# Two reordered stretches of a fused decoder layer: the passes from attention to convolution, and the operand blocks of the first feed-forward unit

## The chip, the cores and the metric

One Trainium2 chip, of which the kernel uses one core. The metric is device time in microseconds (us) of one execution. A core has TensorE (PE in the tables; PEld is its weight load), VectorE (DVE), ScalarE (ACT), GpSimd (POOL) and SyncE (SP), which here only issues transfers. Each engine works through its own queue in order, and they wait for each other by counting semaphores.

## The reference, cut to what matters

Eight sequences of 256 rows and 512 columns pass a pre-norm layer of three residual steps:

```
x = x + attention(layernorm(x))        # 16 heads of 32, rotary on a 128-wide compressed input, softmax over 256 keys
x = x + mixing(layernorm(x), ctx)      # kv[j,i] = v[i]*ctx[j]; causal FFT convolution with k along the 512 columns,
                                       # plus kv*skip, then summed over i with weights ctx[i]  (32 groups of 8 rows)
x = x + ffn(layernorm(x))              # gate, up (512 -> 4096), tanh-GELU(gate)*up, down (4096 -> 512); 4-bit weights with scales
```

## The kernel before

Every float32 product is made of three float16 products: each operand is split into a high half (ScalarE copies it to float16) and a low half (the rest, made by VectorE or GpSimd), and TensorE sums high·high, high·low and low·high.

**Attention** (0 to 336 us of the span) is a software pipeline of steps m, one per head (128 heads). Each engine's queue is written by a loop over m, and the class `Schedule` says in which step a batch's other work stands: `PRO` before the batch's heads, `EPI` behind them, `EPI_END` for the last batch but one (batch 6): the transposes oT and the projection wo of its attention output, the transposes vT of its normed rows and its skip product sk, for row tiles 0 and 1. The steps work one behind the other: ScalarE makes the exponentials and their high half, GpSimd their low half (line 371), TensorE the weighted values (line 503), VectorE divides four heads at a time (`divide`, lines 841 and 842).

**The passage** from attention to mixing (336 to 367.5) treats the last batch by hand: `last_oT`, `last_wo` on TensorE, `last_add`, `last_norm`, `last_skip_term` on VectorE, and the first passes of the mixing: `pairs_of_others(g)` makes the products of pass g for batches 0 to 6 (line 1285, four of 128x448), `low_of_others(g)` their low half (line 1269, on GpSimd), `pairs_of_last` and `low_of_last` those of batch 7. `weights.bits`, `values` and `scaled` (lines 1054 to 1065) decode the feed-forward weights, a third of a unit at a time, on VectorE.

**Mixing** (367.5 to 582) has 32 passes. In a pass TensorE does 30 matmuls of 512 columns (`convolve`, line 1247), VectorE makes the pairs of three passes ahead (`pairs`, line 1285), weighs the result (`weigh`, line 1323) and sums it (`sums`, line 1312); ScalarE makes the high half of the pairs and GpSimd the low half (`low`, line 1276).

**Feed-forward** (582 to the end) has 16 units of 256 hidden columns; a unit is four pairs (blocks tb of 512 rows). Gate and up of a pair are one 2x2 block product by Strassen's scheme in Winograd's form: seven products (line 1542) from seven forms of the input, B11, B21, B22 (plain) and T1, T3, T2, T4 (sums made by GpSimd, `x_sums`). VectorE adds the products up (line 1815). In the first unit these forms are still made: TensorE transposes them (`transposes`, line 1528), ScalarE takes the high half (`x_high`, line 1681), VectorE the low one (`x_low`, line 1811), always in the order of one counter that runs through the four blocks. `early_pair(tb)` makes all seven forms of the block tb+1 between the products of tb, and `down_by_tiles` is the down product of the pair before (line 1549, tiles of 6 matmuls).

The layer norm of the third step is made in quarters of four tiles: `totals`, `centred_squares` and `normed_block` on ScalarE, `minus_means`, `variances_of_squares` and `shifts` on VectorE, `reciprocals` on GpSimd.

## Time and profile before

| what | us |
|---|---|
| median of 3 runs | 1574.6 |
| lowest and highest | 1573.29 and 1577.96 |
| the profiled execution | 1575.47 |
| its span in the profile | 1573.7 |
| busy: PE, DVE, ACT, POOL | 1433.5, 1401.8, 574.4, 465.0 |

The profile is of one execution. Busy time is the time in which an engine works on an instruction; PEclk is the granted TensorE clock as a share of 2.4 GHz. A line in a row is a line of the kernel before. A row of the timeline may merge several equal instructions (x4), and its bracket gives the idle time of the engine just before them and what ended it.

### The profile page before, as it was taken

The page shows a single profiled execution, that of the slowest core. Times are in us where ns is not written, and L with a number is a line of the kernel's source. Part 1 is how long each engine was busy: PE and PEld are TensorE (multiplying, and loading weights), DVE is VectorE, ACT ScalarE, POOL GpSimd, SP SyncE. Part 2 cuts the span into 40 slices and gives each one's busy share as a digit, 9 for nine tenths or more (in the row PEclk, how much of TensorE's full clock was granted, in tenths as well). Part 3 has the DMA queues.
Part 4 walks back from the last instruction along what each step waited for, and adds up shares of the span by engine and source line. Part 5 has one row for each costly group of instructions (what it writes and reads, how often), then busy time and mean ns, then how long its engine had stood idle before and what let it go on. Part 6 is the DMA issues. An engine that isn't in the chain of part 4 may idle for free.

```text
span 1573.7 us, 27213 instructions
## 1 busy us (share of the span) xinstructions
PE 1433.5 (91%) x10976; PEld 979.3 (62%) x10976; DVE 1401.8 (89%) x2018; ACT 574.4 (36%) x912; POOL 465.0 (30%) x358
## 2 busy tenths in 40 slices
PE   4678788869899985889999999999999999999998
PEld 2556556533344445557777777777777777777775
DVE  5788898779999997689999999999999999999975
ACT  3666667742222226432322222222232232232221
POOL 3555566655566643401001011110100100100100
PEclk8899999979999998999999999999999999999999
DMA  7477653311111110000000010010100000000002
GB/s 259 138 191 192 176 146 97 101 54 41 33 40 41 41 40 11 18 28 28 28 28 28 28 36 20 28 41 15 40 27 28 28 27 28 27 28 28 1 1 108
DMA packets 69205, 90.40 MB, mean 57 GB/s; under 512 B 5684, under 2 KB 38964, under 8 KB 68568
## 3 DMA queue, kind: packets, MB, share of 16 engines
q1 hardware_dynamic: 61680, 69.77, 14.4%
q10 hardware_dynamic: 7400, 18.89, 4.6%
q8 instruction: 87, 1.43, 0.4%
q14 instruction: 38, 0.31, 0.1%
HBM read 61.31 MB, written 27.26 MB: 56 GB/s over the span
## 4 chain that ended last, share of the span: by engine, by line
PE 56%; DVE 4%; issue 1%; ACT 1%; POOL 0%; DVEq 0%; ACTq 0%; POOLq 0%
PE ff_p_down L1549 20%; PE ff_p_a L1542 10%; PE ff_p_b L1542 10%; PE ff_p_c L1542 10%; PE ff_p_xT L1542 5%; DVE residual L1804 1%; DVE ff_gate_up L1815 1%; DVE ctx_transposed L1811 1%; DVE residual L1788 0%; DVE ff_gate_up L1852 0%; DVE ff_w_lo L1458 0%; DVE ff_stats L1115 0%; DVE ff_w_lo L1460 0%; DVE ctx_transposed L1857 0%; ACT ff_xn L1165 0%
## 5 line engine op out<-in xcount | busy, mean ns | idle before, releaser
L1704 ACT ACTIVATE ff_gate_up<-ff_gate_up 128x512 f32<-128x512 f32 x128 | 80.7, 630 | 496.4 <-DVE ff_gate_up L1815 496.4
L1078 POOL TENSOR_TENSOR weight_sums<-weights 128x256 f32<-128x256 f32 x32 | 29.5, 922 | 718.9 <-DVE weights L1065 718.9
L1247 PE MATMUL p_conv<-pairs_hi,toeplitz_halves 128*128 128x512 f16 x640 | 195.5, 382 | 9.3 <-DVE weighted_pairs L1323 5.2
L1549 PE MATMUL ff_p_down<-ff_down_hi,norm_t 128*128 128x512 f16 x512 | 195.3, 381 | 8.1 <-DVE ctx_transposed L1857 6.1
L1549 PE MATMUL ff_p_down<-ff_down_lo,norm_t 128*128 128x512 f16 x512 | 195.5, 382 | 0.0
L1549 PE MATMUL ff_p_down<-ff_down_hi,ctx_transposed 128*128 128x512 f16 x512 | 195.4, 382 | 0.0
L371 POOL TENSOR_TENSOR weighted_pairs<-pairs,weighted_pairs 128x512 f16<-128x512 f32 x128 | 152.1, 1191 | 127.8 <-ACT weighted_pairs L675 127.8
L1804 DVE SCALAR_TENSOR_TENSOR residual<-ff_p_down,residual 128x512 f32<-128x512 f32 x256 | 163.5, 678 | 0.9 <-PE ff_p_down L1549 0.9
L1276 POOL TENSOR_TENSOR pairs_lo<-pairs,pairs_hi 128x2048 f16<-128x2048 f32 x30 | 123.6, 4121 | 81.8 <-DVE pairs L1285 75.8
L1542 PE MATMUL ff_p_b<-ctx_transposed,ff_w_hi 128*128 128x256 f16 x528 | 143.9, 273 | 0.0
L1542 PE MATMUL ff_p_b<-norm_t,ff_w_lo 128*128 128x256 f16 x528 | 143.9, 273 | 0.0
L1542 PE MATMUL ff_p_b<-norm_t,ff_w_hi 128*128 128x256 f16 x528 | 143.9, 273 | 0.0
L1542 PE MATMUL ff_p_c<-norm_t,ff_w_hi 128*128 128x256 f16 x512 | 139.6, 273 | 3.4 <-DVE ctx_transposed L1811 3.4
L1542 PE MATMUL ff_p_a<-norm_t,ff_w_hi 128*128 128x256 f16 x512 | 140.0, 273 | 0.0
L1542 PE MATMUL ff_p_a<-ctx_transposed,ff_w_hi 128*128 128x256 f16 x512 | 140.0, 273 | 0.0
L1542 PE MATMUL ff_p_a<-norm_t,ff_w_lo 128*128 128x256 f16 x512 | 139.9, 273 | 0.0
L1542 PE MATMUL ff_p_c<-norm_t,ff_w_lo 128*128 128x256 f16 x512 | 139.6, 273 | 0.0
L1542 PE MATMUL ff_p_c<-ctx_transposed,ff_w_hi 128*128 128x256 f16 x512 | 139.6, 273 | 0.0
L1710 ACT ACTIVATE norm_t<-ff_gate_up 128x512 f16<-128x512 f32 x128 | 80.6, 630 | 157.4 <-DVE ff_gate_up L1852 157.4
L1247 PE MATMUL p_conv<-pairs_lo,toeplitz_halves 128*128 128x512 f16 x320 | 122.3, 382 | 0.0
L1247 PEld LDWEIGHTS p_conv<-pairs_hi,toeplitz_halves 128*128 128x128 f16 x640 | 62.9, 98 | 94.3 <-issue 19.8
L1265 ACT ACTIVATE pairs_hi<-pairs 128x2048 f16<-128x2048 f32 x30 | 57.3, 1910 | 147.7 <-DVE pairs L1285 138.2
(216 smaller groups left out, 3425.8 us busy)
## 6 DMA issues: line engine op xcount, KB each, us to landing
qk_rows<-codes_and_scales SPq DMA_DIRECT2D x96, 128.0 KB, 2.0
codes_and_scales<-packed SPq DMA_DIRECT2D x48, 256.0 KB
codes_and_scales<-scales SPq DMA_DIRECT2D x48, 256.0 KB
toeplitz_rows<-norm_t ACTq DMA_DIRECT2D x16, 640.0 KB, 5.1
toeplitz_halves<-toeplitz_rows SPq DMA_DIRECT2D x32, 256.0 KB, 3.0
pairs_hi<-qk_rows SPq DMA_DIRECT2D x32, 192.0 KB, 2.7
pairs_lo<-qk_rows SPq DMA_DIRECT2D x32, 192.0 KB, 2.7
codes_and_scales<-ctx_natural_in ACTq DMA_DIRECT2D x8, 512.0 KB, 3.7
```

The source lines that it names most:

```text
L371: nc.gpsimd.tensor_tensor(p_lo[:, m % PR], p32[:, m % PR], p_hi[:, m % PR], ALU.subtract).then_inc(s_pl, 1)
L1078: pool_.tensor_tensor(s1, a21, a22, ALU.add).then_inc(self.s_s1, 1)
L1247: last = self.nc.tensor.matmul(self.bank(r, c), self.toe[:, g % self.TR, half, cols], v_[:, g % self.KR, pairs_of], start=(n == 0), stop=( ...
L1265: self.nc.scalar.activation(self.kv_hi[:, g % self.KR], self.kv32[:, g % 2], ACT.Copy).then_inc(self.s_kvhi, 1)
L1276: self.nc.gpsimd.tensor_tensor(self.kv_lo[:, g % self.KR], self.kv32[:, g % 2], self.kv_hi[:, g % self.KR], ALU.subtract).then_inc(self.s_ ...
L1542: last = nc.tensor.matmul(bank[:, c, :], w_[:, r, c, e, w, :], x16(x_, tb, x)[:, e, :], start=(n == 0), stop=(n == 5))
L1549: last = nc.tensor.matmul(down_bank(g, tb, t)[:], h16(h_, tb, n)[:, t * P:(t + 1) * P], w_[:, r, n, :], start=(n == 0 and m == 0), stop=(n ...
L1704: nc.scalar.activation(cc[:, n, 0], cc[:, n, 0], ACT.Gelu_apprx_tanh, scale=GU_OUT).then_inc(s_gelu, 1)
L1710: nc.scalar.activation(h16(HI, p, n), cc[:, n, 0], ACT.Copy).then_inc(s_hhi, 1)
L1804: nc.vector.scalar_tensor_tensor(out=row, in0=down_bank(g, tb, t)[:], scalar=ACCUMULATED, in1=row, op0=ALU.mult, op1=ALU.add).then_inc(s_a ...
L1811: nc.vector.scalar_tensor_tensor(out=x16(LO, tb, k), in0=x_bank(j), scalar=F_SCALE, in1=x16(HI, tb, k), op0=ALU.mult, op1=ALU.subtract).th ...
L1815: nc.vector.tensor_tensor(to, bank[:], other, ALU.add).then_inc(done, 1)
```

## The change

Three things are moved; no operation is added or taken away, apart from where it runs.

1. `EPI_END`: the epilogue of batch 6 is stretched over steps 115 to 129 (it was 115 to 125), with two steps between oT and wo.
2. A block in step 130 of VectorE, ahead of the last division: the pairs of pass 0 of the other batches, and the bits and values of the first third of the weights. They stood after the division. GpSimd's `low_of_others(1)` and `low(2)` go to VectorE, and its additions of batch 7 (`add_skip`) behind all its passes. The decoding of the second third goes from passes 3 and 4 (behind the pairs) to passes 6, 7 and 8 (ahead of the pairs).
3. First feed-forward unit: of the seven forms of block tb+1, `early_pair(tb)` makes only B11, B21, B22 and T1 ahead; T3, T2 and T4 are made inside the pair that uses them. The product S2,T2 goes from second to third place, behind the first two down tiles. The norm of the third and fourth quarter moves with it.

```diff
-    EPI_END = {19: ("oT", 0), 20: ("wo", 0), 21: ("oT", 1), 22: ("wo", 1), 26: ("vT", 0), 27: ("sk", 0),
-               28: ("vT", 1), 29: ("sk", 1)}
+    EPI_END = {19: ("oT", 0), 21: ("wo", 0), 23: ("oT", 1), 25: ("wo", 1), 30: ("vT", 0), 31: ("sk", 0),
+               32: ("vT", 1), 33: ("sk", 1)}
 # GpSimd
                 mix.low_of_others(pool, 0)
                 last_power(0)
-                pool.wait_ge(s_st, HEADS)
-                mix.low_of_others(pool, 1)
                 last_power(1)
-                add_skip(LAST_B, 0)
-                mix.low(pool, 2)
-                add_skip(LAST_B, 1)
                 for g in range(3, XG):
                     mix.low(pool, g)
+                for t in range(TT):
+                    add_skip(LAST_B, t)
 # VectorE
+                    if m == plan.BEFORE_LAST_DIVISION:
+                        dve.wait_ge(s_cT, 16 * KC)
+                        dve.wait_ge(s_vT, LAST_B * TT - 1)
+                        product(dve, "c", LAST_B, 0)
+                        mix.pairs_of_others(0)
+                        product(dve, "qk", LAST_B, QPB - 1)
+                        product(dve, "v", LAST_B, TT - 1)
+                        written(weights.bits(dve, 0, 0))
+                        written(weights.values())
                     norms(m)
...
                 last_skip_term(0)
+                mix.low_of_others(dve, 1)
                 mix.pairs(dve, 2)
                 last_norm(1)
-                written(weights.values())
                 weights.scaled(0, 0)
+                mix.low(dve, 2)
                 last_skip_term(1)
...
                 for g in range(1, XG):
+                    if g == 6:
+                        written(weights.bits(dve, 0, 1))
+                    if g == 7:
+                        written(weights.values())
+                    if g == 8:
+                        weights.scaled(0, 1)
                     if g + 3 < XG:
                         ...
                         mix.pairs(dve, g + 3)
-                    if g == 3:
-                        written(weights.bits(dve, 0, 1))
-                    if g == 4:
-                        written(weights.values())
-                        weights.scaled(0, 1)
 # feed-forward, TensorE, early_pair(tb); ahead(k) is transposes(tb + 1, k)
                     product(0, 0, tb, pA, A11, B11, s_p1)
-                    ahead(0)
-                    pe.wait_ge(s_u3, tb)
-                    product(0, 0, tb, pC, S2, T2, s_p6)
-                    ahead(1)
+                    transposes(tb, T3)
                     pe.wait_ge(s_c21, tb)
                     product(0, 0, tb, pB, A12, B21, s_p2)
-                    ahead(2)
+                    transposes(tb, T2)
                     down_by_tiles(tb - 1, (0, 1))
-                    ahead(3)
+                    pe.wait_ge(s_u3, tb)
+                    product(0, 0, tb, pC, S2, T2, s_p6)
+                    transposes(tb, T4)
                     pe.wait_ge(s_c11, tb + 1)
                     product(0, 0, tb, pB, S1, T1, s_p5)
                     pe.wait_ge(s_q1, tb + 1)
                     product(0, 0, tb, pA, S4, B22, s_p3)
-                    ahead(4)
+                    ahead(B11)
                     pe.wait_ge(s_u2, tb + 1)
                     product(0, 0, tb, pC, A21_S3, T3, s_p7)
-                    ahead(5)
+                    ahead(B21)
                     down_by_tiles(tb - 1, (2, 3))
                     pe.wait_ge(s_v, tb + 1)
                     product(0, 0, tb, pB, A22, T4, s_p4)
-                    ahead(6)
+                    ahead(B22, T1)
```

What the three places look like in the queues follows, before and after. VectorE at the end of attention, from the skip term of batch 6's first tile on (`weights` is the attention output of four heads after division, `pairs` the products of a pass, `magnitude_and_sign_bits` the decoded codes), before:

```order
L880 TENSOR_TENSOR skip_product<-p_conv,codes_and_scales 128x512
L841 RECIPROCAL rden<-p_conv 128x8
L842 TENSOR_TENSOR weights<-p_conv,rden 128x2x128
L880 TENSOR_TENSOR skip_product<-p_conv,codes_and_scales 128x512
L841 RECIPROCAL rden<-p_conv 128x8
L842 TENSOR_TENSOR weights<-p_conv,rden 128x2x128
L1285 TENSOR_TENSOR pairs<-norm_t,ctx_transposed 128x448 x4
L939 SCALAR_TENSOR_TENSOR toeplitz_halves<-p_conv,toeplitz_halves 128x512
```

and after:

```order
L878 TENSOR_TENSOR skip_product<-p_conv,codes_and_scales 128x512
L1287 TENSOR_TENSOR pairs<-norm_t,ctx_transposed 128x448 x4
L1056 TENSOR_SCALAR magnitude_and_sign_bits<-codes_and_scales 128x512
L1057 TENSOR_SCALAR magnitude_and_sign_bits<-codes_and_scales 128x512
L1056 TENSOR_SCALAR magnitude_and_sign_bits<-codes_and_scales 128x512
L1057 TENSOR_SCALAR magnitude_and_sign_bits<-codes_and_scales 128x512
L1063 TENSOR_TENSOR magnitude_and_sign_bits<-magnitude_and_sign_bits 128x1024
L839 RECIPROCAL rden<-p_conv 128x8
L840 TENSOR_TENSOR weights<-p_conv,rden 128x2x128
L878 TENSOR_TENSOR skip_product<-p_conv,codes_and_scales 128x512
L946 SCALAR_TENSOR_TENSOR toeplitz_halves<-p_conv,toeplitz_halves 128x512
```

Nine instructions now stand ahead of the last division, and the second skip term stands behind it.

GpSimd over the same stretch (`weighted_pairs` is the low half of one head's exponentials, `residual` an addition of a skip term), before:

```order
L371 TENSOR_TENSOR weighted_pairs<-pairs,weighted_pairs 128x512 x4
L376 TENSOR_TENSOR residual<-residual,skip_product 128x512
L371 TENSOR_TENSOR weighted_pairs<-pairs,weighted_pairs 128x512 x2
L376 TENSOR_TENSOR residual<-residual,skip_product 128x512
L371 TENSOR_TENSOR weighted_pairs<-pairs,weighted_pairs 128x512 x2
L1269 TENSOR_TENSOR pairs_lo<-pairs,pairs_hi 128x4x448
L395 TENSOR_TENSOR rstd<-var_plus_eps,minus_half 128x1
L1269 TENSOR_TENSOR pairs_lo<-pairs,pairs_hi 128x4x448
```

and after:

```order
L372 TENSOR_TENSOR weighted_pairs<-pairs,weighted_pairs 128x512 x5
L377 TENSOR_TENSOR residual<-residual,skip_product 128x512 x2
L1271 TENSOR_TENSOR pairs_lo<-pairs,pairs_hi 128x4x448
L396 TENSOR_TENSOR rstd<-var_plus_eps,minus_half 128x1 x2
L1278 TENSOR_TENSOR pairs_lo<-pairs,pairs_hi 128x2048 x29
```

The two additions have left the last heads' low halves, and one low half of a pass stands here in place of two.

ScalarE in the feed-forward's first unit, from the second GELU of pair 0 on (`norm_t<-ff_p_xT` or `ff_p_down` is the high half of one form, `ff_sum` the totals of the norm, `ff_down_hi` the down weights, `norm_t<-ff_gate_up` the high half of the hidden block that the down product needs), before:

```order
L1704 ACTIVATE ff_gate_up<-ff_gate_up 128x512
L1681 ACTIVATE norm_t<-ff_p_xT 128x512
L1123 ACTIVATE ctx_transposed,ff_sum<-residual 128x512 x4
L1165 ACTIVATE ff_xn<-residual,ff_minus_mean_rstd,ff_rstd 128x512 x4
L1681 ACTIVATE norm_t<-ff_p_down 128x512 x2
L1133 ACTIVATE ctx_transposed,ff_square_sum<-residual,ff_mean_var 128x512 x4
L1443 ACTIVATE ff_down_hi<-weights 128x1024
L1681 ACTIVATE norm_t<-ff_p_xT 128x512
L1681 ACTIVATE norm_t<-ff_p_down 128x512
L1700 ACTIVATE ff_p<-ff_p_a 128x512
L1681 ACTIVATE norm_t<-ff_p_down 128x512
L1710 ACTIVATE norm_t<-ff_gate_up 128x512
```

and after:

```order
L1705 ACTIVATE ff_gate_up<-ff_gate_up 128x512
L1682 ACTIVATE norm_t<-ff_p_xT 128x512
L1445 ACTIVATE ff_down_hi<-weights 128x1024
L1682 ACTIVATE norm_t<-ff_p_down 128x512
L1125 ACTIVATE ctx_transposed,ff_sum<-residual 128x512 x4
L1701 ACTIVATE ff_p<-ff_p_a 128x512
L1711 ACTIVATE norm_t<-ff_gate_up 128x512
L1682 ACTIVATE norm_t<-ff_p_down 128x512
L1682 ACTIVATE norm_t<-ff_p_xT 128x512
L1167 ACTIVATE ff_xn<-residual,ff_minus_mean_rstd,ff_rstd 128x512 x4
```

The norming of the third quarter (`ff_xn`) and the squares of the fourth have gone behind the high half of the hidden block.

## Rows read from the trace of the kernel before

**Rows 1.** Stretches: engine busy (instructions), then PE clock, DMA share, GB/s.

```profile
336.00:367.50 31.50, 21.91 (x85) 10.10 (x85) 30.90 (x36) 8.33 (x9) 16.41 (x6) 0.80 0.03 9
367.50:582.00 214.50, 204.28 (x921) 89.31 (x921) 213.89 (x132) 55.41 (x29) 126.33 (x38) 0.98 0.14 39
618.80:702.50 83.70, 61.03 (x417) 44.01 (x418) 61.39 (x102) 37.23 (x72) 21.62 (x18) 0.90 0.06 20
702.50:1573.70 871.20, 864.20 (x6480) 633.65 (x6480) 803.06 (x1231) 241.76 (x371) 96.78 (x112) 1.00 0.10 30
```

**Rows 2.** Waits of PE, 618.8 to 702.5: total us, times, longest.

```profile
PE ff_p_down L1528 <- DVE ctx_transposed L1811: 9.6, 4, 5.2
PE ff_p_down L1549 <- DVE ctx_transposed L1857: 4.9, 3, 2.7
```

**Rows 3.** Timeline, end of attention: start us, us, engine, line, operation.

```profile
331.19 1.27 POOL L376 TENSOR_TENSOR residual<-residual,skip_product 128x512 f32<-128x512 f32 x1
...
334.74 0.50 PE L503 MATMUL p_conv<-ff_xn,weighted_pairs 128*128 128x33 f16 x12 [0.65 <-POOL weighted_pairs L371]
335.27 0.21 DVE L841 RECIPROCAL rden<-p_conv 128x8 f32<-128x8 f32 x1 [4.86 <-PE p_conv L503]
```

**Rows 4.** Timeline: end of batch 6's second wo, and its norm.

```profile
315.75 0.38 PE L521 MATMUL p_conv<-bias_rows_o,weight_sums 128*128 128x512 f16 x1
...
320.02 1.08 DVE L869 TENSOR_SCALAR weight_sums<-residual,mean_var,rstd 128x512 f32<-128x512 f32 x1
321.13 1.53 DVE L875 SCALAR_TENSOR_TENSOR skip_product<-weight_sums,skip_sb,codes_and_scales 128x512 f32<-128x512 f32 x1
322.58 1.38 DVE L869 TENSOR_SCALAR weight_sums<-residual,mean_var,rstd 128x512 f32<-128x512 f32 x1
```

**Rows 5.** Timeline of DVE, 339 to 368, four of its rows.

```profile
339.36 5.61 DVE L1285 TENSOR_TENSOR pairs<-norm_t,ctx_transposed 128x448 f32<-128x448 f32 x4
...
347.75 3.80 DVE L1055 TENSOR_SCALAR magnitude_and_sign_bits<-codes_and_scales 128x512 uint16<-128x512 uint16 x1
...
361.14 4.56 DVE L1061 TENSOR_TENSOR magnitude_and_sign_bits<-magnitude_and_sign_bits 128x1024 uint16<-128x1024 uint16 x1
...
367.48 2.35 DVE L1323 TENSOR_TENSOR weighted_pairs<-p_conv,ctx_transposed 128x1024 f32<-128x1024 f32 x2
```

**Rows 6.** Timeline of POOL, same stretch, two of its rows.

```profile
347.55 3.71 POOL L1269 TENSOR_TENSOR pairs_lo<-pairs,pairs_hi 128x1792 f16<-128x1792 f32 x1
...
361.04 4.11 POOL L1276 TENSOR_TENSOR pairs_lo<-pairs,pairs_hi 128x2048 f16<-128x2048 f32 x1 [0.89 <-ACT pairs_hi L1265]
```

**Rows 7.** Timeline of DVE: three such operations while POOL is idle.

```profile
335.86 2.22 DVE L1285 TENSOR_TENSOR pairs<-norm_t,ctx_transposed 128x448 f32<-128x448 f32 x4
...
347.07 0.42 DVE L1055 TENSOR_SCALAR magnitude_and_sign_bits<-codes_and_scales 128x512 uint16<-128x512 uint16 x1
...
405.65 2.27 DVE L1285 TENSOR_TENSOR pairs<-norm_t,ctx_transposed 128x2048 f32<-128x2048 f32 x1
```

**Rows 8.** Timeline of POOL and DVE in pass 4 of the mixing.

```profile
396.09 4.10 POOL L1276 TENSOR_TENSOR pairs_lo<-pairs,pairs_hi 128x2048 f16<-128x2048 f32 x1 [3.27 <-DVE pairs L1285]
...
396.29 4.97 DVE L1065 TENSOR_TENSOR weights<-magnitude_and_sign_bits,codes_and_scales 128x1024 f32<-128x1024 f16 x1
```

**Rows 9.** Chain that ended last: start us, us, what.

```profile
685.67 4.45 PE ff_p_down L1549 x12
...
702.47 2.75 PE ff_p_down L1549 x12
```

**Rows 10.** Timeline of ACT and DVE in the first feed-forward unit.

```profile
624.84 2.93 ACT L1165 ACTIVATE ff_xn<-residual,ff_minus_mean_rstd,ff_rstd 128x512 f32<-128x512 f32 x4 [0.45 <-DVE ff_minus_mean_rstd L1160]
...
631.45 1.04 ACT L1443 ACTIVATE ff_down_hi<-weights 128x1024 f16<-128x1024 f32 x1
...
625.51 1.22 DVE L1065 TENSOR_TENSOR weights<-magnitude_and_sign_bits,codes_and_scales 128x1024 f32<-128x1024 f16 x1
639.20 0.68 DVE L1857 TENSOR_TENSOR ctx_transposed<-ff_gate_up,norm_t 128x512 f16<-128x512 f32 x1
```

More of the change, by code:

```diff
@@ L103 @@
     FIRST, LAST = -31, HEADS + 3
+    BEFORE_LAST_DIVISION = HEADS + 2
     PRO = {-21: ("xT", 0), -19: ("xT", 1), -17: ("c", 0), -14: ("qk", 0), -10: ("qk", 1), -8: ("v", 0),
@@ L977, in _ @@
                 last_variance(0)
-                product(dve, "qk", LAST_B, QPB - 1)
-                product(dve, "v", LAST_B, TT - 1)
-                written(weights.bits(dve, 0, 0))
                 last_norm(0)
@@ L1951, in early_pair @@
                     sum_c21(tb)
-                    ahead(5)
                     previous(2, 3)
@@ L1956, in early_pair @@
                     hidden(tb, 1)
-                    ahead(6)
+                    if tb == 1:
+                        norm.shifts(dve, 3)
+                    ahead(B22, T1)
                 def pair(g, r, tb, last, written):
```

82 lines of the change are left out of this document (39 added, 43 removed).

## The prediction, made before the changed kernel was run

> **What bounds the kernel now.** I read the table of stretches first, then the waits and the timeline of the stretches that are not full. From 702.5 us on TensorE is busy for 864.2 of 871.2 us at the full clock [rows 1]: fifteen feed-forward units that the change doesn't touch, and nothing there can be won. In the mixing VectorE is busy for 213.9 of 214.5 us and TensorE for 204.3 [rows 1]: VectorE sets the pace, and every instruction of its queue counts. In the passage ahead of it VectorE is busy for 30.9 of 31.5 us [rows 1], but part of that is standing still beside GpSimd (below). The end of attention waits for a chain: VectorE idles 4.86 us for the last weighted values, which wait for GpSimd's low halves [rows 3]. The first feed-forward unit has slack on every engine: of 83.7 us TensorE works 61.0 and VectorE 61.4 [rows 1], and TensorE mostly waits for low halves of input forms and of the hidden block, both made by VectorE [rows 2].
>
> So there are two clocks to follow: VectorE's queue up to 582 us, and the moment at which the first unit lets TensorE run full (702.5). What each gains is gained whole, since all behind it is a full queue.
>
> **Part 1, the end of attention.** The point is T, at which TensorE can transpose the last attention output. Before, the last weighted values end at 335.24 [rows 3], the division takes 0.6 and T is 336.1. Batch 6's second wo ends at 316.1 [rows 4]. Stretching the epilogue puts two steps of heads ahead of it; I follow it to about 318.0, so 1.9 later. From there its norm takes as long as before, whichever heads stand between: before, add, moments, power and two norms ran from 316.1 to about 324.7, 8.6 us, three of their instructions prolonged beside GpSimd (1.08, 1.53 and 1.38 us) [rows 4]. After: to 326.7; the first skip term brings VectorE to 327.4. The heads are through by then or soon after (about 328), since GpSimd no longer has two additions of 1.27 [rows 3] between its last low halves.
>
> Now the new block: four products 2.22 [rows 7], four bit operations at a pitch of 0.34 (0.42 for the last alone [rows 7]), 1.4, and values 0.65 (a short uint16 operation): 4.3 us. One addition of GpSimd falls into it. What that costs the rows bound: the same four products took 5.61 [rows 5] where GpSimd was busy, 2.22 where not [rows 7], so VectorE stands until GpSimd's instruction has ended; an addition is 1.27 us. I take 1.2 (0 if it misses, 2.4 if a low half is met too). Then division 0.6 and the second skip term 0.65, which TensorE now waits for also: T = 327.4 + 4.3 + 1.2 + 1.3 = 334.2. **Gain at T: 1.9**, bounds 0 and 4. The block fills idle time, but is longer than what is left of it: the last division waits for VectorE instead of for the heads.
>
> The Trainium skill, on its page "SBUF — State Buffer", section "Who interferes with whom", says that a VectorE instruction with two SBUF inputs and a GpSimd instruction that reads SBUF exclude each other, and that the one that starts first keeps the shared ports for its whole length. By that rule, which speaks against putting the block beside GpSimd's last heads and additions, the sum below would be 11.3 with GpSimd first twice, and 13.7 with VectorE first. The trace agrees in the rows just named, 5.61 against 2.22 us.
>
> **Part 2, the passage.** Before, from T to the first weighing W it is 367.48 - 336.09 = 31.4 us [rows 5]. On VectorE's queue this goes: four bit operations, 4.8 us, of which the last took 3.80 beside GpSimd's low half of 3.71; values 4.56 beside another of 4.11 [rows 5, 6]; and 0.9 of the second norm, which ran beside an addition. These come: low half of the other batches' pass 1 and of pass 2 on VectorE. No row shows them there; the nearest is a product of the same length and two SBUF inputs, 2.27 for 2048 elements [rows 7], so 2.0 for 1792 and 2.2 for 2048. The first norm now waits openly for GpSimd's power, about 0.6. Sum: -4.8 - 4.6 - 0.9 + 4.2 + 0.6 = -5.5. Unchanged stays the 5.61 of the second set of products [rows 5]: GpSimd's first low half still starts beside it. TensorE must be ready: its first pass starts after the low half of the last batch at about T + 15.7, runs 6.5 us, and the second skip product is there before VectorE reaches it at T + 26. **Gain 5.4**, bounds 3 and 6: W = T + 26.
>
> **Part 3, the mixing.** The same instructions on VectorE, but the weights' scaling took 4.97 us beside a low half of 4.10 [rows 8], where the same operation takes 1.22 alone [rows 10]. After, bits, values and scaling stand between a weighing and the next pairs. In the steady pass GpSimd works from the end of the pairs to just before the end of the weighing (4.1 us against sums and weighing of 4.5), so it is idle there. **Gain 3.7**, bounds 2.5 and 4. Can TensorE follow? It needs 30 x 6.5 = 195 us for passes 2 to 31, VectorE gives it about 207 from W to the end of the last convolution. GpSimd's additions, now last, fall into 7 us that it has to spare. So the feed-forward begins 1.9 + 5.4 + 3.7 = 11.0 earlier.
>
> **Part 4, the first feed-forward unit** (times as in the trace before). Product 1 of pair 1 no longer waits for seven forms and starts at 618.8 instead of 630.0. But then the down product needs the hidden block's low half. Its chain is: scaled weights at 626.7, down weights' high half 1.04, form T1 0.6, four totals 2.5, product and hidden high half 1.1, low half 0.7: 632.6, against 639.9 before [rows 10]. TensorE idles there for 9 us, comes back at 1.2 GHz (twelve matmuls took 4.45 us after idling, 2.75 after work [rows 9]) and ends pair 1 at about 647.3, ten before the old 657.2. In pair 2 the lead goes: the form B22 of block 2 stands on ScalarE behind the norming of the fourth quarter (2.93 [rows 10]), which waits for VectorE's shift at about 652.7. So B22's low half is there at 656.8, and TensorE, held at the transposes of T2 by the counter of low halves, idles from 651 to 658.4. Pair 2 ends at 673 instead of 676. In pair 3 the sums of unit 1's weights come late on GpSimd (behind x_sums of block 3), sum, additions and scaling on VectorE last until 680, B22 follows at 681.4, and TensorE waits again, 3 us. The last additions of pair 2 that unit 1 waits for come at 700.8 instead of 702.2. TensorE's idle time is about 25 us of unevenly placed waits where 22.7 were, with the same slow restarts. **Gain 1.5**: the order removes the long waits at the beginning, and VectorE's queue, which ends the unit, is as long as before. Bounds: +6, if TensorE stays at 2.4 GHz twice (1.7 each) and B22 comes 3 us sooner; -4, if each of three pairs waits 2 us more for a form of its own.
>
> **Sum**: 1.9 + 5.4 + 3.7 + 1.5 = 12.5. Against the profiled execution 1575.5 - 12.5 = 1563.0 (span 1561.2); that run is 0.9 above the median, so **1562.0** for the median.
>
> **The rivals.**
> - *The unit starts fuller*: parts 1 to 3 as above, part 4 at its upper bound. Speaks for it that VectorE works only 61 of 84 us [rows 1]; against it that each lead found ends at one chain through ScalarE. 1557.5.
> - *Own forms cost more than they free*: T3, T2 and T4 pass TensorE, ScalarE, VectorE and TensorE within their pair, with no other product to hide the way. Part 4 at -4 or -5: 1568.
> - *The passage gives nothing*: the block delays the division until T isn't earlier, and low halves on VectorE cost 4.1 each like on GpSimd, not 2.1: 0 + 1.5 + 3.7 + 1 = 6, or 1568 to 1570. Against it: operations of two SBUF inputs all go at the pace of [rows 7].
> - *Slower than before*: TensorE's queue is held at the transposes of T2 in all three pairs, because B22 waits behind the fourth quarter's norm in pair 2 and behind VectorE's decoding in pair 3, and each delay moves the next pair's hidden block. It decides the sign once the first unit loses over 11 us, that is, once TensorE idles more than 34 us in it, some 11 a pair; at 14 a pair it would be 1574.6 - 11.0 + 20 = 1584. Against it: VectorE has 22 us to spare there.
> - *The change doesn't do what it says* (decoding in the mixing still meets GpSimd): 3.7 less, 1565.7, inside the range.
>
> **How the numbers follow.** Forecast 0.62 (1559 to 1566), fuller unit 0.13, own forms cost 0.12, passage gives nothing 0.07, slower 0.06. A measurement of this kernel tells 0.3% (4.7 us) from no change. Faster by more: all but the slower case and small parts of two others, 0.90; within 0.3%: 0.05; slower: 0.05. The range of 8 in 10 goes from 1556 to 1569: it takes in the upper case and the two at 1568.
>
> **What would show it.** Right: the last division follows the block without idling; the bits and values take 0.4 and 0.7 us each; W about 7 us earlier; the scaling in pass 8 takes 1.2; the feed-forward starts at about 571; the first unit lasts as long as before within 3 us, with a wait of 6 at T2 in pair 2. Wrong: a VectorE instruction of over 3 us anywhere in the mixing, a new wait of TensorE in it, or more than 30 us of TensorE's waits in the first unit.

## The result, and the profile after

The changed kernel takes 1565.44 us at the median of six runs (1559.77 to 1569.03), against 1573.87 for the kernel before in the same comparison (1572.15 to 1577.96). The ratio is 0.9938, 95% interval 0.9918 to 0.9958. It is 8.4 us faster; I had forecast 1562.0, that is 12.5 faster. Direction and range held; the gain was a third smaller than forecast.

The profiled execution (span 1557.9 us) is 15.8 us shorter than the one before (1573.7), nearly twice the difference of the medians. This is the first thing to understand, since every comparison by stretches rests on it. I put the bounds at the same events as before: TensorE's transposes of the last attention output (T), the first weighing (W), the first feed-forward matmul, 36.4 us behind it (618.8 before), and the last residual addition that the second unit waits for. This is the table of stretches after (engine busy and instructions, then PE clock, DMA share, GB/s; it answers [rows 1]):

```profile
0.00:328.60 328.60, 253.10 (x2882) 177.12 (x2882) 267.94 (x475) 210.94 (x396) 190.31 (x172) 0.94 0.55 160
328.60:354.65 26.05, 22.59 (x80) 9.91 (x81) 22.79 (x28) 8.33 (x9) 6.41 (x4) 0.76 0.09 31
354.65:565.80 211.15, 203.76 (x928) 88.81 (x926) 210.23 (x132) 55.43 (x30) 126.42 (x40) 1.00 0.14 39
565.80:602.20 36.40, 26.82 (x200) 24.44 (x201) 29.41 (x57) 21.13 (x39) 12.97 (x11) 0.86 0.11 30
602.20:686.74 84.54, 61.97 (x411) 43.31 (x409) 59.90 (x100) 36.57 (x70) 19.15 (x18) 0.84 0.06 19
686.74:1557.90 871.16, 864.22 (x6480) 633.68 (x6480) 803.39 (x1231) 241.80 (x371) 96.70 (x112) 1.00 0.09 30
```

The last row stands still (871.2 both times). The passage is 5.4 shorter and the mixing 3.7, the first unit is 0.8 longer. Attention up to T is 7.4 shorter, and that is the surprise, so I look where in it. VectorE's divisions serve as milestones. The 28th (heads 108 to 111) is the last that stands ahead of everything the change touches. It starts at 301.33 us in the profile before and at 294.34 in the one after: 7.0 of the 7.4 us arise where no instruction was moved.

The end of attention, timeline of VectorE after (answers [rows 3] and the first of [rows 7]):

```profile
321.29 0.69 DVE L878 TENSOR_TENSOR skip_product<-p_conv,codes_and_scales 128x512 f32<-128x512 f32 x1 [0.75 <-PE p_conv L527]
321.89 3.29 DVE L1287 TENSOR_TENSOR pairs<-norm_t,ctx_transposed 128x448 f32<-128x448 f32 x4
325.11 0.41 DVE L1056 TENSOR_SCALAR magnitude_and_sign_bits<-codes_and_scales 128x512 uint16<-128x512 uint16 x1
...
326.56 0.69 DVE L1063 TENSOR_TENSOR magnitude_and_sign_bits<-magnitude_and_sign_bits 128x1024 uint16<-128x1024 uint16 x1
327.29 0.21 DVE L839 RECIPROCAL rden<-p_conv 128x8 f32<-128x8 f32 x1
```

and of TensorE, which waits behind it:

```profile
328.66 0.66 PE L415 MATMUL p_conv<-tables_sb,weights 128*128 128x128 f32 x2 [5.26 <-DVE skip_product L878]
```

The idle 4.86 us ahead of the last division is gone; the block runs straight into the division. But now TensorE waits 5.26 us: the weighted values it made last had ended at 322.45. The four pairs took 3.29 beside GpSimd's addition, 1.1 more than alone.

The passage, four rows of VectorE (answer [rows 5]):

```profile
331.93 5.61 DVE L1287 TENSOR_TENSOR pairs<-norm_t,ctx_transposed 128x448 f32<-128x448 f32 x4
...
345.11 2.02 DVE L1271 TENSOR_TENSOR pairs_lo<-pairs,pairs_hi 128x1792 f16<-128x1792 f32 x1
...
351.63 2.28 DVE L1278 TENSOR_TENSOR pairs_lo<-pairs,pairs_hi 128x2048 f16<-128x2048 f32 x1
...
354.65 1.22 DVE L1325 TENSOR_TENSOR weighted_pairs<-p_conv,ctx_transposed 128x1024 f32<-128x1024 f32 x1
```

The 3.80 and 4.56 us of before are gone, the two low halves cost 2.02 and 2.28, and the 5.61 is still there. In the mixing the scaling of pass 8 (answers [rows 8]):

```profile
407.91 1.22 DVE L1067 TENSOR_TENSOR weights<-magnitude_and_sign_bits,codes_and_scales 128x1024 f32<-128x1024 f16 x1
```

TensorE's waits in the first unit, 565.8 to 686.8 us: total, times, longest (answers [rows 2]):

```profile
PE ff_p_down L1551 <- DVE ctx_transposed L1858: 9.2, 2, 8.9
PE ff_p_down L1530 <- DVE ctx_transposed L1812: 8.7, 2, 5.8
...
PE ff_p_b L1544 <- DVE ff_gate_up L1816: 1.8, 1, 1.8
PE ff_p_down L1551 <- DVE residual L1805: 1.7, 2, 1.6
```

Many waits of 1 to 5 us have become one of 8.9 (the first down tiles), 5.8 and 2.9 (the T2 transposes of pairs 2 and 3) and 1.8 (sum_c21 of pair 3, behind VectorE's decoding). These rows show the chain to the 5.8:

```profile
636.85 0.16 DVE L1162 SCALAR_TENSOR_TENSOR ff_minus_mean_rstd<-ff_mean_var,ff_rstd 128x4 f32<-128x4 f32 x1
637.04 2.93 ACT L1167 ACTIVATE ff_xn_odd<-residual,ff_minus_mean_rstd,ff_rstd 128x512 f32<-128x512 f32 x4 [3.10 <-DVE ff_minus_mean_rstd L1162]
640.48 1.29 DVE L1812 SCALAR_TENSOR_TENSOR ctx_transposed<-ff_p_down,norm_t 128x512 f16<-128x512 f32 x2 [3.48 <-ACT norm_t L1682]
641.32 0.46 PE L1530 MATMUL ff_p_down<-tables_sb,ff_x_sums 128*128 128x128 f32 x1 [5.80 <-DVE ctx_transposed L1812]
```

VectorE's shift, ScalarE's norming of the fourth quarter, the low halves of B22 and T1 of block 2 behind it, and only then TensorE. ScalarE idled 3.10 us for the shift with B22's high half queued behind the norming.

### The profile page after: what moved, and what is told of

Same layout as the page of the kernel before. It is cut to its first block, busy times and chain, and to the rows that moved or that the text cites. A ratio compares the mean times of both kernels' runs of the same rounds, so it can differ in the third digit from the quotient of the medians.

```text
span 1557.9 us, 27212 instructions
## 1 busy us (share of the span) xinstructions
PE 1432.5 (92%) x10976; PEld 977.3 (63%) x10976; DVE 1393.7 (89%) x2020; ACT 574.2 (37%) x912; POOL 452.0 (29%) x356
## 4 chain that ended last, share of the span: by engine, by line
PE 57%; DVE 4%; ACT 1%; POOL 1%; issue 0%; DVEq 0%; POOLq 0%; ACTq 0%
PE ff_p_down L1551 21%; PE ff_p_c L1544 10%; PE ff_p_b L1544 10%; PE ff_p_a L1544 10%; PE ff_p_xT L1544 5%; DVE residual L1805 1%; DVE ff_gate_up L1816 0%; DVE residual L1789 0%; ACT ctx_transposed L1135 0%; DVE ctx_transposed L1812 0%; DVE ff_gate_up L1853 0%; DVE ff_stats L1117 0%; DVE weights L1067 0%; DVE ff_w_lo L1462 0%; DVE ff_w_lo L1460 0%
## 5 line engine op out<-in xcount | busy, mean ns | idle before, releaser
L1278 POOL TENSOR_TENSOR pairs_lo<-pairs,pairs_hi 128x2048 f16<-128x2048 f32 x29 | 118.4, 4083 | 89.1 <-DVE pairs L1287 73.2
```

The lines of the kernel that those rows point to most:

```text
L1278: engine.tensor_tensor(self.kv_lo[:, g % self.KR], self.kv32[:, g % 2], self.kv_hi[:, g % self.KR], ALU.subtract).then_inc(self.s_kvlo, 1)
```

## The experiments

All kernels start from the changed one unless said otherwise, and each result has its own profile. What I measure in a profile is the distance between events, from the 28th division on, so that what happens ahead of it drops out. Six kernels were timed once only, and such a time decides nothing beside a scatter of 10 us: epi_old 1571.43, low_pool 1562.69, dec34 1567.42 and norm_late 1562.95 (the kernel before beside them 1570.97), hidden_first 1560.17 and unit_full2 1555.26 (beside 1573.45). What is read from them rests on one profile each.

### Which part gives how much, and what varies

`before_again` and `after_again` are the two kernels once more.

> The kernel before, unchanged, profiled once more. Theory A (the first 300 us differ from execution to execution, whatever the kernel): between the two profiles at hand the 28th division of VectorE starts at 301.33 us (before) and 294.34 us (after), though no instruction ahead of it was changed; in this third profile it starts anywhere from 293 to 303, the span follows it, and the distance from it to the end is 1272.4 within 1.5 us. Rival B (the change shortens the first 300 us): it starts at 301.3 within 1 us again. Time ratio 1.000.

> The changed kernel, unchanged, profiled once more. Theory A: the 28th division starts anywhere from 293 to 303 us; from it to the end it is 1263.6 us (1557.9 - 294.3) within 1.5, so 8.8 less than in the kernel before. Rival B: it starts at 294.3 within 1 us. Time ratio 0.994, some 8.5 to 9 us less.

`att` has the whole change but for the first feed-forward unit, `ff` that unit's order alone.

> The change up to the end of the mixing alone; the feed-forward is that of the kernel before. Theory A: the gain is 0.5 up to the transposes of the last attention output, 5.3 up to the first weighing, 3.7 in the mixing, 9.6 in sum, and the new order of the first feed-forward unit costs 0.8: this kernel is 9.6 us faster than before (ratio 0.9939) and about 1 us faster than the whole change. Rival C (the first unit's order gains 1.5 as forecast, and the profile of one execution misled): this kernel is 1.5 us slower than the whole change, about 7 faster than before (0.9955).

> The new order of the first feed-forward unit alone; attention, passage and mixing are those of the kernel before. Theory A: 0.8 us slower than before (ratio 1.0005, between 0 and 2 us), the stretch from the first feed-forward matmul to the last addition that the second unit waits for 120.9 us against 120.1. Rival C: 1.5 us faster (0.999).

Measured against 1572.38 us of the kernel before in the same comparison: before_again 1573.48 (ratio 1.000, 0.9979 to 1.002), after_again 1565.51 (0.9947, 0.9921 to 0.9973), att 1562.35 (0.9939, 0.9913 to 0.9965), ff 1574.72 (1.0007, 0.9983 to 1.0032). The times alone can't tell att from the whole change; the profiles can. In us (D28 is the start of the 28th division, the unit runs from the first feed-forward matmul to the last addition that the second unit waits for, idle is the unit less TensorE's busy time in it):

| kernel | D28 | D28 to T | T to W | W to unit | unit | idle in it | the rest |
|---|---|---|---|---|---|---|---|
| before | 301.33 | 34.76 | 31.39 | 214.90 | 120.09 | 32.2 | 871.2 |
| before_again | 296.94 | 34.72 | 31.38 | 214.91 | 119.63 | 31.0 | 871.2 |
| after | 294.34 | 34.32 | 25.99 | 211.17 | 120.92 | 32.1 | 871.2 |
| after_again | 302.34 | 34.73 | 25.76 | 211.15 | 121.66 | 32.5 | 871.2 |
| att | 291.64 | 34.37 | 25.93 | 211.17 | 119.39 | 31.1 | 871.2 |
| ff | 299.92 | 34.70 | 31.37 | 214.92 | 121.65 | 32.5 | 871.2 |

Theory A holds and rival B falls: the same kernel before has D28 at 301.33 and 296.94, the same kernel after at 294.34 and 302.34. From D28 to the end it is 1272.4 and 1271.9 before, 1263.6 and 1264.5 after: 8.1 us, beside differences of the medians of 8.4 and 8.0. Rival C falls too, as far as one profile of each can say: att's old unit takes 119.4, ff's new one 121.65 (more profiles of both orders follow below).

Why D28 moves is only narrowed down. Over the kernels with these queues up to D28 it lay between 291.64 (att) and 303.72 (unit_full2, below). TensorE's waits for DMA up to there, att:

```profile
PE p_conv L483 <- DMA pairs_lo<-weight_sums: 10.8, 7, 2.3
PE p_conv L467 <- DMA pairs_hi<-qk_rows: 4.6, 1, 4.6
PE p_conv L483 <- DMA pairs_hi<-weight_sums: 1.3, 2, 0.9
```

and unit_full2:

```profile
PE p_conv L483 <- DMA pairs_lo<-weight_sums: 17.8, 7, 6.4
PE p_conv L467 <- DMA pairs_hi<-qk_rows: 4.4, 1, 4.4
PE p_conv L483 <- DMA pairs_hi<-weight_sums: 3.1, 4, 1.4
```

16.7 against 25.3 us: 8.6 of the 12.1 stand beside the same few transfers landing later. TensorE's busy time up to D28 is also 3.6 longer there (231.66 against 228.10, at a mean granted clock of 0.93 against 0.94). But these two profiles are the extremes. Between the profiles before and after, which lie 7.0 us apart, the same waits are 22.7 and 21.7 us, so 1.0 of the 7.0, and TensorE's waits for VectorE differ by 4.4 (43.9 and 39.5). The cause of the scatter stays open.

### The passage, one edit at a time

`epi_old`: batch 6's epilogue in its old steps.

```diff
-    EPI_END = {19: ("oT", 0), 21: ("wo", 0), 23: ("oT", 1), 25: ("wo", 1), 30: ("vT", 0), 31: ("sk", 0),
-               32: ("vT", 1), 33: ("sk", 1)}
+    EPI_END = {19: ("oT", 0), 20: ("wo", 0), 21: ("oT", 1), 22: ("wo", 1), 26: ("vT", 0), 27: ("sk", 0),
+               28: ("vT", 1), 29: ("sk", 1)}
```

> The changed kernel, with batch 6's epilogue in the old steps 115 to 125. Theory S (the last division waits for VectorE's block, which waits for batch 6's norm, so the stretch of the epilogue costs what it delays the norm): from the 28th division to the transposes of the last attention output 32.4 us, 1.9 less than the 34.3 of the changed kernel. Rival H (the heads are delayed instead, as TensorE and GpSimd do the epilogue ahead of them): 34 to 36 us.

D28 to T takes 37.19, more than either expected; H is the right one, S falls. VectorE and GpSimd in it:

```profile
329.04 5.21 DVE L1287 TENSOR_TENSOR pairs<-norm_t,ctx_transposed 128x448 f32<-128x448 f32 x4
...
330.63 1.64 POOL L377 TENSOR_TENSOR residual<-residual,skip_product 128x512 f32<-128x512 f32 x1
332.23 3.02 POOL L372 TENSOR_TENSOR weighted_pairs<-pairs,weighted_pairs 128x512 f16<-128x512 f32 x2
```

The projections ahead of the heads push the last heads behind them, so VectorE's block falls beside GpSimd's last low halves, and both are prolonged. With the block ahead of the division the stretch is worth 2.5 to 2.9 us, against the 34.3 to 34.7 of the other profiles. Without the block there it is worth more, as `both` shows below.

`low_pool`: the low halves of passes 1 and 2 on GpSimd again.

```diff
 # VectorE
                 last_skip_term(0)
-                mix.low_of_others(dve, 1)
                 mix.pairs(dve, 2)
                 last_norm(1)
                 weights.scaled(0, 0)
-                mix.low(dve, 2)
 # GpSimd
                 last_power(0)
+                mix.low_of_others(pool, 1)
                 last_power(1)
-                for g in range(3, XG):
+                for g in range(2, XG):
```

> The changed kernel, with the low halves of passes 1 and 2 of the mixing back on GpSimd. Theory A (the passage gained by fewer meetings of the two engines, not by less work): VectorE loses 4.3 us of work (2.02 and 2.28), but instructions of two inputs (pairs of pass 2, weights' scaling, skip terms) meet low halves of 3.7 and 4.1 us, some 3 us each; the stretch from the transposes of the last attention output to the first weighing is 26 to 29 us (26.05 before this edit). Rival P (only the bits and values had to leave the passage; the low halves are free on GpSimd): the stretch is 21.8 to 23.

T to W is 27.29, 1.5 longer than the 25.8 around it: theory A, inside its range, though by another meeting than I named. VectorE and GpSimd in it:

```profile
343.02 3.57 POOL L1270 TENSOR_TENSOR pairs_lo<-pairs,pairs_hi 128x1792 f16<-128x1792 f32 x1
343.09 3.78 DVE L962 TENSOR_SCALAR weight_sums<-residual,mean_var,rstd 128x512 f32<-128x512 f32 x1 [0.68 <-POOL rstd L396]
```

The last batch's first norm, 0.55 us where GpSimd is idle, stood for the whole low half. With it TensorE's work behind that norm starts later, and at the end VectorE waits 2.32 us for the last skip product. So with 4.3 us less work on VectorE the stretch is longer: the move pays for itself by the meeting it avoids. Only the low half of pass 1 made that meeting. That of pass 2 (355.79, 4.30 us) prolonged nothing ahead of W, and moving one of the two alone was not tried.

`dec34`: the second third's decoding back in passes 3 and 4 of the mixing.

```diff
-                    if g == 6:
-                        written(weights.bits(dve, 0, 1))
-                    if g == 7:
-                        written(weights.values())
-                    if g == 8:
-                        weights.scaled(0, 1)
                     if g + 3 < XG:
                         ...
                         mix.pairs(dve, g + 3)
+                    if g == 3:
+                        written(weights.bits(dve, 0, 1))
+                    if g == 4:
+                        written(weights.values())
+                        weights.scaled(0, 1)
```

> The changed kernel, with the second third's decoding in the mixing back in passes 3 and 4 behind the pairs. As forecast (step 3): the scaling meets GpSimd's low half again (about 5 us instead of 1.2) and the time from the first weighing to the first feed-forward matmul is 3.7 us longer, 214.9 against 211.2. Rival: GpSimd's other order in the new passage has shifted its low halves against VectorE, and it is within 1 us of 211.2.

W to the unit takes 214.92 instead of 211.16: 3.76, as forecast, and the two rows are back:

```profile
384.44 4.39 POOL L1277 TENSOR_TENSOR pairs_lo<-pairs,pairs_hi 128x2048 f16<-128x2048 f32 x1 [2.99 <-DVE pairs L1286]
384.93 4.98 DVE L1066 TENSOR_TENSOR weights<-magnitude_and_sign_bits,codes_and_scales 128x1024 f32<-128x1024 f16 x1
```

### The first feed-forward unit

`norm_late`: the norming of the fourth quarter waits until block 2's own forms T3 and T2 are out.

```diff
-                    if tb == 1:
-                        normed_block(2)
+                    if tb < 3:
+                        normed_block(tb + 1)
                     x_high(tb, T4)
...
                     gelu(tb, 1)
-                    if tb == 1:
-                        normed_block(3)
                     ahead(B22, T1)
```

> The changed kernel, with the norming of the fourth quarter on ScalarE moved from ahead of block 2's forms B22 and T1 (in pair 1) to behind block 2's forms T3 and T2 (in pair 2). Theory D (the order of the first feed-forward unit lost because the form B22 of block 2 stands behind that norming, which waits for VectorE's shift): TensorE's wait of 5.8 us at the T2 transposes of pair 2 falls below 1 us, and the unit (first feed-forward matmul to the last addition that the second unit waits for) takes 117 us, between 115.5 and 118.5, against 120.9 and 121.7 in two profiles. Rival Q (VectorE's queue sets the unit's end whatever TensorE does in its middle): the wait goes, but comes back in pair 3, and the unit takes 120.5 or more.

The wait falls from 5.80 to 2.23 us, not below 1, and the unit takes 119.84, between the two expectations:

```profile
644.52 0.84 PE L1530 MATMUL ff_p_down<-tables_sb,ff_x_sums 128*128 128x128 f32 x4 [2.23 <-DVE ctx_transposed L1810]
```

By the total neither theory is settled, and the reason came out of the experiments above. epi_old, dec34 and low_pool have the changed kernel's unit unaltered, and it takes 123.38, 123.38 and 119.45 in them. The rows of the unit in low_pool:

```profile
570.24:689.69 119.45, 85.82 (x609) 65.44 (x610) 89.28 (x156) 57.70 (x107) 32.12 (x29) 0.89 0.07 23
```

and in epi_old:

```profile
575.05:698.43 123.38, 90.65 (x608) 68.79 (x609) 89.37 (x156) 57.71 (x107) 32.09 (x29) 0.83 0.07 22
```

The same matmuls are busy for 85.8 or 90.7 us, at a mean granted clock of 0.89 or 0.83. TensorE's idle time is 33.6 and 32.7. So the totals differ by what the clock did, while idle time stays within 31.8 to 33.6 in all six profiles of this order. By idle time norm_late is clear: 29.2 (119.84 less 90.69 busy) instead of 32.5, 3.3 us better, which is theory D's mechanism with 2.2 us of the wait left over, since B22 and T1 still stand behind VectorE's scaling.

`hidden_first` adds to norm_late that pair 0's second hidden half is split ahead of the fourth quarter's totals.

```diff
 # ScalarE, first_pair
                     x_high(1, 2)
+                    hidden_high(0, 1)
                     decoded_hi(act, 0, 0, DOWN, True)
                     x_high(1, T1)
-                    totals(3)
 # VectorE, first_pair
                     weights.scaled(0, DOWN)
-                    x_low(1, T1)
+                    hidden_low(0, 1)
                     decoded_lo(dve, 0, 0, DOWN)
+                    x_low(1, T1)
```

(early_pair(1) has totals(3) behind T3 and T2, and minus_means(3) behind T2's low half.)

> The kernel norm_late (the changed kernel with the norming of the fourth quarter behind block 2's forms T3 and T2) and, in addition, the hidden block's second half of pair 0 is halved into float16 parts ahead of the four totals of the fourth quarter: its high half ahead of the down weights' decoding on ScalarE, its low half right behind the scaling on VectorE, the totals behind T3 and T2 and minus_means(3) behind T2's low half. Theory D (TensorE's 8.9 us wait for the first down tiles is a chain of scaling, down weights' high half, T1, four totals, product and hidden high half): the wait falls to 5.5 us, 3.4 less, and the unit is 3 us shorter than norm_late at equal clock (119.8, or 116 to 117.5). Rival Q (VectorE's queue sets the end of each pair): the wait falls, but the same time comes back at the T2 transposes of pairs 2 and 3, and the unit takes 119 to 121.

The wait falls to 5.59, as expected, and the unit by more than expected (TensorE, the first down tile):

```profile
620.87 0.59 PE L1551 MATMUL ff_p_down<-ff_down_hi,norm_t 128*128 128x512 f16 x1 [5.59 <-issue]
```

The unit takes 112.3, below the 116 to 117.5 that I gave; its idle time is 25.2, 4.0 less than in norm_late. The other 3.5 of the difference are clock (busy 87.1 against 90.7). Rival Q falls: nothing came back in pairs 2 and 3, where the waits of 2.2, 1.8 and 2.9 us are the same as in norm_late.

`unit_full2` and `unit_full3` move VectorE's decoding for unit 1 out of the chains. The core of it:

```diff
 # VectorE, early_pair(tb)
                     x_low(tb, T2)
+                    if tb > 1:
+                        values(written)
+                        weights.scaled(1, tb - 2)
+                    if tb == 3:
+                        decoded_lo(dve, 1, 1, 0)
                     sum_u2(tb)
...
-                    if tb == 2:
-                        decoded_lo(dve, 1, 1, 0)
                     sum_c21(tb)
+                    ahead(B22)
...
-                    values(written)
-                    weights.scaled(1, tb - 1)
```

> hidden_first, and in addition the decoding for the second unit leaves the chains: values and scaling of its first and second third go into the next pair, ahead of sum_u2, where VectorE stood idle 3.8 and 5.0 us; the low halves of the gate and up weights go behind sum_c21 or into the same place; B22 and T1 are halved right behind sum_c21. Theory D: the waits for sum_c21 (1.8 us, pair 3) and for the T2 transposes (2.2 and 2.9 us) fall to 0.5 or less each, and the unit takes 110 to 114 us. Rival Q: VectorE's work of the unit is the same, so that TensorE waits for it elsewhere: 115.5 to 119.

> unit_full2 with the two chains shortened that set its remaining waits: in pairs 1 and 2 the second GELU and the hidden product go ahead of T1's halves and of the residual additions (1.7 and 2.4 us of waits for hidden low halves), in pair 3 the low half of the up weights goes from behind sum_c21 to behind sum_c22_u3, with its high half ahead of the first GELU (3.5 us of wait for it). Theory D: from the 28th division to the end 1246 to 1248.5 us, against 1249.7 in unit_full2, 1255.0 in hidden_first and 1264.0 in the changed kernel; in time about 1549 us at the median, 0.985 of the kernel before (0.983 to 0.987). Rival Q (VectorE is the bound by now): 1249 to 1250.5, ratio 0.986 to 0.988.

unit_full2 (its unit is taken to end 871.2 us before the end, as in all the others, also for `both` below): unit 106.7, below the expected 110 to 114, idle 24.6, from D28 to the end 1249.7. The waits for sum_c21 and for T2 are gone as expected; in their place TensorE waits for hidden low halves (1.7 and 2.4 us), and once, at the second unit's first product, for the up weights, whose sums GpSimd got late (TensorE):

```profile
680.26 0.28 PE L1544 MATMUL ff_p_a<-norm_t,ff_w_hi 128*128 128x256 f16 x1 [3.45 <-DVE ff_w_lo L1462]
```

unit_full3 brings that one to 0.2 and the other two to 2.7 together, while waits for residual additions grow from 1.0 to 2.8: unit 104.9, idle 21.7. From D28 to the end it is 1248.8, between the ranges of theory D and rival Q, so that it settles neither; W came 1.1 later behind T than in the others, at a lower clock (below). Its time is 1551.09 us (1546.18 to 1558.47), ratio 0.9857 (0.9827 to 0.9887).

### The block behind the last division, and the fastest version

`both` is unit_full3 with the block of step 130 behind the last division, ahead of `last_oT_low(0)`, the epilogue still stretched.

> unit_full3, and the block (products of pass 0, bits and values of the first third) behind the last division instead of ahead of it, with batch 6's epilogue stretched as in the changed kernel. Theory V (TensorE's transposes of the last attention output waited 5.3 us for VectorE's block, while the heads had ended; behind the division the block takes 4.3 us, of which TensorE's transposes and ScalarE's copy hide about 2): from the 28th division to those transposes 29.5 us instead of 34.6, from there to the first weighing 28.2 instead of 25.8, together 57.7, 2.7 less than the 60.4 of the changed kernel; the time is 2.7 us below unit_full3. Rival N (VectorE's queue is full from the last norm of batch 6 on, so that the place of the block doesn't matter): together 60 to 60.8, time as unit_full3.

Timeline of VectorE, then of TensorE, in `both`:

```profile
324.33 0.21 DVE L839 RECIPROCAL rden<-p_conv 128x8 f32<-128x8 f32 x1 [0.55 <-PE p_conv L501]
...
325.89 3.29 DVE L1286 TENSOR_TENSOR pairs<-norm_t,ctx_transposed 128x448 f32<-128x448 f32 x4
...
332.49 4.32 DVE L1286 TENSOR_TENSOR pairs<-norm_t,ctx_transposed 128x448 f32<-128x448 f32 x4
```

```profile
326.08 1.06 PE L415 MATMUL p_conv<-tables_sb,weights 128*128 128x128 f32 x8 [0.83 <-DVE skip_product L878]
332.04 3.59 PE L555 MATMUL p_conv<-weighted_pairs,toeplitz_halves 128*128 128x512 f16 x8 [4.90 <-DVE toeplitz_halves L937]
```

D28 to T is 29.99 and T to W 28.00, together 57.99, against 60.3 and 60.5 in the two profiles of the changed kernel: 2.4 us less, on theory V's side, but only in part by its mechanism. TensorE's 5.3 us of waiting ahead of the transposes are down to 0.8, and it waits 4.9 behind them instead, of which VectorE later feels 0.30. What theory V named is there: VectorE's wait of 1.85 + 0.22 us for ScalarE's copies in the changed kernel is gone. The second set of products takes 4.32 instead of 5.61, since it begins later beside GpSimd's low half: another 1.3, which theory V did not have. Against them stand new waits of VectorE: 0.55 and 0.29 for the last heads and the second skip term, and those 0.30. The block pays 1.1 for an addition in either place. And T itself comes at D28 + 30.0, where it was 34.7 in the kernel before: with the block out of the way, the stretched epilogue lets the heads end 5.7 us sooner (28.2 us behind D28 instead of 33.9). The whole kernel takes 1548.76 us (1543.15 to 1558.08), ratio 0.9839 (0.981 to 0.9868), the fastest of all. The 2.3 us between it and unit_full3 agree with the 2.4 but are inside the scatter of both. From D28 to the end the two profiles are equal, 1248.8, since its unit took 108.45 here with idle 21.6, the same idle time as in unit_full3 and 3.6 us more busy time. That the place of the block gains is read from the passage alone.

## Why the prediction was right or wrong

Gains in us, forecast and measured (means of the profiles above that have the part; the unit is 119.7 in three profiles with the old order, 121.7 in six with the new):

| part | forecast | bounds | measured |
|---|---|---|---|
| 1, up to T | 1.9 | 0 to 4 | 0.2 |
| 2, T to W | 5.4 | 3 to 6 | 5.4 |
| 3, mixing | 3.7 | 2.5 to 4 | 3.7 |
| 4, first unit | 1.5 | -4 to +6 | -2.0 |
| sum | 12.5 | | 7.3 (D28 to the end 8.1, medians 8.4) |

**Part 1: the path was right, the gain was lost on it.** D28 to T was 34.7 in three profiles before and 34.3 to 34.7 in nine after, so the 0.2 is no more than that spread. From D28, batch 6's second wo ends 16.8 us on instead of 14.8: 2.0, beside the 1.9 that I followed. The block needs 5.4 (forecast 4.3 + 1.2), and the last 1.4 (1.3). Between them lies the error: "its norm takes as long as before, whichever heads stand between" gave 9.4 us from the wo to the block (318.0 to 327.4), and it took 10.75 (311.14 to 321.89), so that the block starts at D28 + 27.55 where I had 26.07. The second skip product took 1.53 beside GpSimd where it had taken 0.75, and VectorE waited 0.75 for the projection of the skip term. That wait I had put at nothing, although the kernel before has it, and longer:

```profile
326.59 0.69 DVE L880 TENSOR_TENSOR skip_product<-p_conv,codes_and_scales 128x512 f32<-128x512 f32 x1 [1.85 <-PE p_conv L529]
```

I carried over a duration that depends on which instructions of GpSimd stand beside it, in a place where the change shifts exactly that. And I took T as the goal: the heads had ended 5 us before the block did. epi_old shows that without the stretch T would have come 2.5 later than before. both, which up to T differs from the kernel before by the stretch alone, has T 4.7 earlier, and that behind the division the block costs 2.4 less in all: ahead of it, the block took back nearly all that the stretch had won. That was the alternative to weigh.

**Part 2: right** (5.4 in the mean of nine profiles, 4.4 to 5.6 in the single ones). 2.02 and 2.28 against 2.0 and 2.2, the power's wait 0.68 against 0.6, the 5.61 unchanged. low_pool adds why it pays. The rule I cited from the Trainium skill ("SBUF — State Buffer", "Who interferes with whom") gives two ends, 11.3 and 13.7 in the sum. In the block it is the case in between: one meeting, 1.1 us.

**Part 3: right**, and shown by undoing it (3.76).

**Part 4: the wrong sign, and the working did not close.** The sign rests on profiles: 119.4 to 120.1 us in three with the old order, 119.45 to 123.4 in six with the new, so that a single one can hide it; the times of `ff` (1.0007, 0.9983 to 1.0032) can't tell it. The order of events was followed well: the waits of 9, 7.4 and 3 us forecast for the first down tiles and the two T2 transposes came as 8.9, 5.8 and 2.9. Two things went wrong. I missed the wait for sum_c21 in pair 3 (1.8), behind the low half of the gate weights on VectorE's queue. And I wrote "idle time is about 25 us where 22.7 were" and a gain of 1.5 together; both can hold only if TensorE works 3.8 us less, for which nothing spoke. Idle time in that stretch was 22.6 after (84.54 less 61.97) and 22.7 before: the order won no idle time, it gathered many short waits into a few long ones. Over the whole unit idle is 32.5 in the mean of six profiles against 31.4 in three, and busy 89.2 against 88.3, since long idling is followed by work at the lower clock. These sum to the 2.0; of them the 0.9 of busy time is small beside its own scatter, 85.8 to 91.6. "Each lead found ends at one chain through ScalarE" was true, and norm_late and hidden_first show that these chains were a matter of where two instructions stand, 3.3 and 4.0 us of idle time; so "VectorE's queue, which ends the unit" was wrong, with VectorE busy 89 of 120 us and the unit going down to 105.

**The rivals.** "Own forms cost more than they free" had the sign of part 4, at half its size (-2.0 against -4 or -5), but the waits came by the mechanism of "Slower": the transposes of T2 held because B22 stood behind the fourth quarter's norm in pair 2, which norm_late shows, and behind VectorE's decoding in pair 3, a wait that was gone once unit_full2 had moved that decoding and B22. "Slower" needed 34 us of idling and got 22.6. Of "the passage gives nothing" the first half came true: the block delayed the division until T was only 0.2 earlier. Its second half fell, since the low halves cost 2.02 and 2.28 on VectorE and not 4.1. "The unit starts fuller" fell with part 4. "The change doesn't do what it says" fell with the scaling of pass 8 at 1.22 and with dec34. That the time fell into the range is in part luck: parts 1 and 4 missed by 1.7 and 3.5 us, each for a reason that the prediction does not have, and stayed within their bounds. W is 5.6 us earlier, counted from D28, where I had forecast about 7.

## What to carry to other kernels

Where a profile is one execution, set the two traces against each other from the last event that the change can't have moved: here that took 7 us of false gain out, and left stretches of which all but the first unit repeat within 1.3 us, where the totals scatter by 10. Judge an order by the idle time of the engine that paces it, and let its busy time tell separately what the clock did. Before filling an idle place ahead of a hand-over with other work, look at whether another engine waits for that hand-over and whether the work is as well hidden behind it.

## What the runs showed of the hardware that I had not expected

- The same feed-forward unit took 119.45 to 123.38 us in six profiles, with idle time of 31.8 to 33.6 and busy time of 85.8 to 91.6. The twelve matmuls of the first down tiles took 5.3 us in the changed kernel's profile, in norm_late (each after 8.9 idle) and in hidden_first (after 5.6 idle), but 4.1 in unit_full2 (after 5.6 idle), and twelve such matmuls took 2.75 after work [rows 9]. In the first three the granted clock is 0.50 of full speed, 1.2 GHz, over the whole twelve; in unit_full2 it is back near 2.4 from the seventh on (0.95 in the mean of the two us from there). The Trainium skill, "TensorE: Matmul & The Clock Gate", "Part 1: The HAM clock gate", says that how many matmuls run at the lower clock when a kernel starts varies from run to run of one kernel. The traces agree, behind a wait inside the kernel, with the 5.3 and 4.1 us just given.
- In unit_full3 that reached VectorE's side: the passage ran at a mean clock of 0.73 instead of 0.84 in after_again, TensorE was busy 23.0 instead of 21.7 us, and VectorE waited 1.13 us for the last skip product. T to W was 26.98 instead of 25.76.
- A VectorE instruction with one tensor input was held as long as those with two: the norm L962 took 3.78 us beside GpSimd's 3.57, 0.55 otherwise.
- The start of the 28th division ranged over 12 us between executions with the same queues ahead of it; of the other stretches only the first unit moved by more than 1.3 us, by 3.9.
